# A four-layer graph network: the last neighbour sum as a dense product over a transposed byte matrix, and an iota read from PSUM

## The edit

In the first pass the fp32 iota is copied once into a PSUM bank, and `onehots` reads it there in place of the bf16 row in SBUF; `onehots2` is left as it was. The last gather pass, its index table `dst_by_src`, its DVE, PE and ACT parts and the 98 end gathers go. In their place:

- He is computed ahead of the projection; the projection writes to `AG`, SP stores it to `node_table` and loads it back with rows paired (`(m p e) d -> p m (e d)`), so that block K = 2m + e holds the nodes 256m + 2p + e, and ACT and DVE split it in three terms.
- SP reads the byte matrix by a transposing DMA of 16-bit elements: for column pair m (256 bytes wide) and 1792 rows (896 for the virtual rows) it lands 128 partitions x 1792 words, of which the low and the high bytes are two tiles. Three such blocks are held (`RAWP`). ACT or DVE casts one byte of each word (stride two) to a bf16 tile of the ring of five; ACT has five of eight tiles.
- PE first sums the virtual rows (98 tiles of 896 columns, six matmuls each), which are turned and split in three terms too, then for each of 7 groups of 1792 source nodes multiplies 98 tiles and 7 one-hot tiles that DVE makes from `row_f`, which add the virtual rows' sums to their nodes.
- Block 3's MLP (two groups per column group), the turning of the sums and the last additions are written between the tiles. The loop is written out in full on each engine.

The diff, cut to its core:

```diff
+            iota_p = bank(7)[:, 0:P]
+            then(dve.tensor_copy(iota_p, iota_f[:, :]))
...
-                    t = dve.tensor_tensor(OH[:, s, d, :, 0:w], rowbc(iota_b[:, 0:w], KC),
+                    t = dve.tensor_tensor(OH[:, s, d, :, 0:w], rowbc(iota_p[:, 0:w], KC),
                                           bc(KEYS[:, d, bass.ds(q, KC)], [P, KC, w]), ALU.is_equal)
...
+        TILE = [(0, K) for K in range(NJ)] + [(g + 1, K) for g in range(NJ // (2 * GT)) for K in range(NJ + NV)]
+        ON_ACT = [K < NJ and n % 8 in (0, 2, 3, 5, 7) for n, (_, K) in enumerate(TILE)]
...
             table_out(1)
-            gather_pass(same_src, order_idx, runs, N4, NIT)
...
+            sp.wait_ge(sem("table_out"), TP + 16)
+            sp.dma_start(AG.rearrange("p (m y) -> p m y", y=2 * D), table.rearrange("(m p e) d -> p m (e d)", p=P, e=2)).then_inc(sem("pair_table"), 16)
...
+            sp.wait_ge(sem("terms"), UE + NG2)
+            for b, (g, m) in enumerate(PAIR):
+                if b >= 3:
+                    for n in pair_tiles(b - 3):
+                        if ON_ACT[n]:
+                            sp.wait_ge(sem("conv_a"), A_AT[n])
+                        else:
+                            sp.wait_ge(sem("conv_d"), D_AT[n])
+                rows = adj_pairs[NP:NP + NV * P, m * P:(m + 1) * P] if g == 0 else adj_pairs[(g - 1) * 2 * QW:g * 2 * QW, m * P:(m + 1) * P]
+                sp.dma_start_transpose(RAWP[b % 3][:, 0:rows.shape[0]].unsqueeze(1), rows).then_inc(sem(f"ring_in{b % 3}"), 16)
+                if m == NJ // 2 - 1 and g >= 2:
+                    out_rows(g - 2)
+            out_rows(NG2 - 1)
...
-            gather_pass("fwd", N4 - NCH, 16 * NIT, 32, TP + 16)
-            runs_done(3)
-            pool.wait_ge(*dve_at("he_ready"))
-            ends(AG, runs64, endrow[1], 2 * NG)
...
+            for K in range(NJ):
+                n = FIRST[0, K]
+                made(n)
+                for t in range(3):
+                    for h, c, w in ((0, 0, 512), (1, 512, NV * P - 512)):
+                        m = pe.matmul(PS[h * D:(h + 1) * D, 0:w], TERMS[t][:, K * D:(K + 1) * D], RINGE[n % NR][:, c:c + w],
+                                      start=K == 0 and t == 0, stop=K == NJ - 1 and t == 2, skip_group_check=True)
+                m.then_inc(sem("ring_free"), 1)
+            for g in range(NG2):
+                for K in range(NJ + NV):
...
+                    made(n)
+                    stat = (lambda t: TERMS[t][:, K * D:(K + 1) * D]) if K < NJ else (lambda t: VT3[:, t, (K - NJ) * D:(K - NJ + 1) * D])
+                    products(stat, RINGE[n % NR], 2 * ((g + 1) % 2) * 512, 0, K == 0, K == NJ + NV - 1).then_inc(sem("ring_free"), 1)
...
+                if ON_ACT[n]:
+                    b = pair_of(n)
+                    act.wait_ge(sem(f"ring_in{b % 3}"), 16 * (RE // NR + b // 3 + 1))
+                    act.wait_ge(sem("ring_free"), RE + n + 1)
+                    raw = RAWP[b % 3].bitcast(U8).rearrange("p (s e) -> p s e", e=2)
+                    w = NV * P if g == 0 else 2 * QW
+                    act.copy(RINGE[n % NR][:, 0:w], raw[:, 0:w, K % 2]).then_inc(sem("conv_a"), 1)
...
-            project(QE, make_e, lambda g: dve.tensor_scalar(group(T, g), zo, 1.0, None, ALU.mult))
-            dve.sem_inc(sem("t_ready"), 1)
-
             then(dve.tensor_tensor(v3(Hn), bc(vin[:, :], [P, NJ, D]), rowbc(w1row[:, :], NJ), ALU.mult))
             then(dve.scalar_tensor_tensor(Hn[:, :], Hn[:, :], 0.0, AG[:, :], ALU.max, ALU.add))
+            project(QE, make_e, lambda g: dve.tensor_scalar(group(AG, g), zo, 1.0, None, ALU.mult))
+            dve.sem_inc(sem("t_ready"), 1)
...
+                        dve.wait_ge(sem("ring_free"), RE + n + 1)
+                        dve.tensor_scalar(RINGE[n % NR], Zf[:, 0:2 * QW], srel[:, K - NJ:K - NJ + 1], None, ALU.is_equal).then_inc(sem("conv_d"), 1)
```

More of the change, by code:

```diff
@@ L592, in _, with out_rows @@
             table_out(1)
[L593 to L602 removed]
+            sp.wait_ge(sem("table_out"), TP + 16)
+            sp.dma_start(AG.rearrange("p (m y) -> p m y", y=2 * D), table.rearrange("(m p e) d -> p m (e d)", p=P, e=2)).then_inc(sem("pair_table"), 16)
+            def out_rows(g):
+                sp.wait_ge(sem("x_ready"), g + 1)
+                sp.dma_start(out[:, g * GW2:(g + 1) * GW2], X[:, g * GW2:(g + 1) * GW2]).then_inc(sem("out"), 16)
+            sp.wait_ge(sem("table_out"), TP + 16)
+            sp.wait_ge(sem("terms"), UE + NG2)
[11 more added lines that the diff above has]
+            out_rows(NG2 - 1)
             sp.wait_ge(sem("out"), 16 * NG2)
@@ L819, in project_pairs @@
                 products(NG2 - 1)
[L821 to L833, removed]
-                with pe.Fori(1 if beside is None else NG + 1, NIT) as it:
-                    for i in range(4):
-                        step(it, i, False)
-                back(3, n0 + (NCH - 1), n0 - 1)
             pe.wait_ge(*dve_at("consts"))
@@ L1457, in mlp @@
                     act.activation(HS[:, GW:2 * GW], bank(7)[:, 0:GW], ACT.Relu, bias=l3b1[:, 0:1]).then_inc(sem("hs_ready"), 1)
-            gather_pass(N4 - NCH, 2 * NIT, beside=mlp)
+            act.wait_ge(sem("pair_table"), 16)
+            for g in range(NG2 + 1):
+                if g < NG2:
+                    act.copy(cols(TERMS[0], g), cols(AG, g)).then_inc(sem("hi"), 1)
+                if g >= 1:
+                    act.wait_ge(sem("rest"), UE + g)
+                    act.copy(cols(TERMS[1], g - 1), REST[(g - 1) % 2]).then_inc(sem("mid"), 1)
@@ L1803, in _ @@
             then(dve.tensor_tensor(VAL, W1i, RN, ALU.add))
-            then(dve.tensor_tensor(W1, RN, own_s, ALU.mult))
-            for k in range(NV):
-                t = dve.tensor_reduce(srow_f[:, k:k + 1], W1[:, k * VW:min((k + 1) * VW, TILES)], AX.X, ALU.max)
-            then(t)
-            then(dve.tensor_copy(srow[:, :], srow_f[:, :]))
             for k in range(NV):
@@ new lines, in gather3 @@
+                e = ends_e[:, j:j + GT, :]
+                z = Z3S.rearrange("p (j d) -> p j d", d=K3)
+                hs = has[1][:, j:j + GT]
+                sp_ = span[1][:, j:j + GT]
+                if k == 0:
+                    then(dve.tensor_tensor(carried, rowbc(CRE[:, 0:NS], GT), bc(sp_, [P, GT, NS]), ALU.mult))
+                    then(dve.tensor_tensor(sums, e[:, :, 0:NS], bc(hs, [P, GT, NS]), ALU.mult))
+                    then(dve.tensor_tensor(sums, sums, carried, ALU.add))
@@ L2124 @@
+            for k in range(5):
+                finish(NG2 - 1, k)
 def kernel(**inputs):
```

336 lines of the change are left out of this document (205 added, 131 removed).

## The program it belongs to

```python
# block 0: maximum over neighbours (both directions), then a product
edge_features = neighbors * (1.0 + coef * ew[:, None])
pooled = jax.nn.relu(edge_features @ pool_w.T + pool_b)
agg = jax.ops.segment_max(pooled, all_dst, num_segments=x.shape[0])
# block 1: four layers of a graph convolution
agg = jnp.zeros_like(hw).at[dst].add(enorm * hw[src])
# block 2: a sum over the edges of a source node
h_x = relu(x @ W1.T); h_e = relu(edge_w[:, None] @ W2.T); h_mu = relu(mu @ W3.T)
cat_feat = jnp.concatenate([h_x[dst], h_e, h_mu[dst]], axis=1)
agg = jax.ops.segment_sum(cat_feat, src, num_segments=n_nodes)
agg = relu(agg @ W4.T)
return relu(h_x + h_mu + agg)
# block 3: sums, maxima and means of edge attributes per source node, then an MLP of two products
```

## Where the time went without the edit

| what | value |
|---|---|
| median of three runs | 13636.7 us |
| the profiled execution's own time | 13645.14 us |
| its span, first to last instruction | 13643.3 us |
| mean granted TensorE clock | 0.686 |
| busy, share of span: PE, DVE, ACT, POOL | 56%, 42%, 38%, 55% |
| bytes moved by DMA | 1712.19 MB, mean 125 GB/s |
| POOL's three large groups: gathers L626 (x3328), byte scatters L692 (x1664), record scatters L656 (x1664) | 3643.3, 1738.8, 1625.1 us busy |

### One profiled run, no edit

How to read it: one execution, slowest core, us unless ns; L and a number is a source line. 1 busy time by engine, 2 the same in 40 slices (tenths; PEclk the granted TensorE clock), 3 DMA queues, 4 the chain that set the end, 5 groups by cost and what they waited for, 6 DMA issues and landing times.

```text
span 13643.3 us, 225841 instructions
## 1 busy us (share of the span) xinstructions
PE 7701.3 (56%) x60690; PEld 5491.1 (40%) x60690; DVE 5790.5 (42%) x10211; ACT 5137.6 (38%) x8214; POOL 7536.0 (55%) x7181
## 2 busy tenths in 40 slices
PE   3333333358888845545530399999999994421111
PEld 2222222246666633434430255565665653311110
DVE  5555555546666634455430234434434443211112
ACT  0111111035555523412220388888888881100000
POOL 5888888777777775777777600000000004777777
PEclk6555555567777766656655699999999995555555
DMA  4444444323333389826630377676776762333332
GB/s 135 142 140 136 141 139 141 117 72 92 91 91 91 91 64 195 210 58 139 138 86 0 93 205 205 189 205 188 206 206 187 206 191 44 66 66 66 66 67 57
DMA packets 2566524, 1712.19 MB, mean 125 GB/s; under 512 B 1443526, under 2 KB 2379052, under 8 KB 2566020
## 3 DMA queue, kind: packets, MB, share of 16 engines
q1 hardware_dynamic: 2183220, 1216.73, 35.6%
q0 software_dynamic: 229568, 212.09, 7.2%
q10 hardware_dynamic: 153360, 277.67, 5.5%
HBM read 1148.08 MB, written 557.48 MB: 125 GB/s over the span
## 4 chain that ended last, share of the span: by engine, by line
POOL 50%; PE 25%; issue 19%; DVE 2%; DMA 2%; SPq 1%; POOLq 1%; ACT 0%; DVEq 0%; ACTq 0%
POOL G L626 25%; PE PS L1061 24%; POOL adj L692 12%; POOL records L656 11%; POOL AG L674 1%; SPq L494 1%; POOL EA L713 1%; DMA AG<-runs,endrow_src 0%; DMA G<-node_table,IDX 0%; PE PS L764 0%; POOLq L692 0%; DMA AG<-adj 0%; DMA dinv_n<-dinv 0%; PE PS L1089 0%; SPq L338 0%
## 5 line engine op out<-in xcount | busy, mean ns | idle before, releaser
L626 POOL DMA_INDIRECT G<-node_table,IDX x3328 | 3643.3, 1095 | 2121.6 <-issue 1103.8
L1411 ACT CAST AG<-AG 128x1792 bf16<-128x1792 uint8 x1176 | 1969.4, 1683 | 781.3 <-DMA AG<-adj 675.8
L1952 DVE CAST AG<-AG 128x1792 bf16<-128x1792 uint8 x1176 | 1286.4, 1094 | 1993.2 <-PE PS L1061 1537.9
L1061 PE MATMUL PS<-AG,T 128*64 128x512 bf16 (+1 forms) x17696 | 2050.3, 354 | 91.0 <-ACT AG L1411 62.7
L692 POOL DMA_INDIRECT adj<-OH,EA x1664 | 1738.8, 1045 | 654.2 <-issue 554.6
L656 POOL DMA_INDIRECT records<-RT,IDX x1664 | 1625.1, 977 | 530.6 <-issue 505.9
L721 POOL DMA_INDIRECT AG<-node_table,srow x28 | 32.1, 1147 | 2600.9 <-issue 2600.9
L1061 PEld LDWEIGHTS PS<-AG,T 128*64 128x64 bf16 x17696 | 1001.0, 110 | 766.7 <-ACT AG L1411 66.6
L1597 DVE TENSOR_TENSOR_SCAN S<-M,S,PS 128x512 f32<-128x512 bf16 x414 | 528.5, 1277 | 1711.5 <-PE PS L738 1707.9
L1061 PE MATMUL PS<-AG,RT 128*64 128x512 bf16 (+1 forms) x8848 | 1208.5, 353 | 0.0
L1150 ACT COPY R<-PS 128x512 f32<-128x512 f32 x416 | 243.9, 586 | 2520.5 <-PE PS L747 2520.5
(11 more groups left out here) (332 smaller groups left out, 14044.2 us busy)
## 6 DMA issues: line engine op xcount, KB each, us to landing
AG<-adj SPq DMA_DIRECT2D x2940, 224.0 KB, 2.9
adj<-Z ACTq DMA_DIRECT2D x105, 1568.0 KB
G<-records SPq DMA_DIRECT2D x624, 128.0 KB
M<-same_dst SPq DMA_DIRECT2D x416, 128.0 KB
fill_rows<-Z ACTq DMA_DIRECT2D x104, 512.0 KB, 2.6
G<-node_table,IDX POOLq DMA_INDIRECT x3328, 2.7
runs_l<-R SPq DMA_DIRECT2D x208, 256.0 KB
G<-fill_rows SPq DMA_DIRECT2D x208, 256.0 KB
```

The lines of the kernel that those rows point to most:

```text
L626: pool.indirect_dma_start(G[:, i, q * D:(q + 1) * D], None, table, bass.IndirectOffsetOnAxis(ap=IDX[:, i, q:q + 1], axis=0)).then_inc(sem( ...
L1061: m = pe.matmul(PS[h * D:(h + 1) * D, base + c:base + c + w], stat(t), rhs[:, h * QW + c:h * QW + c + w], start=start and t == 0, stop=Fal ...
L1411: act.copy(RING[i], RAW[i]).then_inc(sem("conv_a"), 1)
L1952: dve.tensor_copy(RING[i], RAW[i]).then_inc(sem("conv_d"), 1)
```

## Measured

Change in run time: -11.1%.

The changed kernel takes **12120.9 us** (median of 8 runs, 12095.2 to 12137.1) against 13637.6 for the kernel before (8 runs): ratio 0.8888, interval [0.8878, 0.8897]. The forecast was 12150, range 11950 to 12900. The profiled execution has a span of 12131.4 us and a time of its own of 12133.2, 12.3 over the median; before, the two spans compared are 13643.3 and 12131.4, so 1511.9 us went.

The account below looks back on a forecast made before the run. POOL was taken to bound the gather passes, PE the layers. Span 13643.3 less 339 (first part) and 1146 (second) gave 12158, then 12152 as a median, rounded to 12150 us; range 11950 to 12900.

Parts of the forecast that it names:

- First part: First gather pass: iota in PSUM stops one-hots holding POOL's gathers; gain 339 us, between 0 and 495.
- the term for the holders that stay: First gather pass: the scan and two multiplications still hold gathers; 0.75 us per chunk, between 0.5 and 1.0.
- Second part: Last stage: products on PE replace the last gather pass and end gathers; 2247 us before, gain 1146.
- virtual rows: Start of the last stage's product: 98 tiles of six matmuls each, with half blocks to bring; 70 us.
- MLP: Last stage: the MLP of the node sums on PE, 14 groups, half of 8.02 us each; 56 us.
- stalls: Last stage: waits of the tile ring and raw blocks, and code loading; 60 us, between 0 and 120.
- the price of a block: Last stage's transposing DMA: 1792 pieces of 256 bytes at ordinary-piece price; 2.03 us of engine time.
- hidden, at 78% of the engines' time: Last stage: the transposing DMA at 2.03 us per block stays behind PE, which needs 2.6 us per tile pair.
- Rival 1: Last stage: the DMA is the bound, deciding from 2.6 us per block; 12614 us at 4.06; chance 0.16.
- rival 2: First gather pass: one-hots still hold POOL despite the PSUM iota; 12489 us; chance 0.08.
- rival 3: Last stage: PE stays at 1.2 GHz; 13052 us; chance 0.05.
- rival 4: Last stage: the transposing DMA goes in small pieces, 10.5 us per block, making the kernel slower; 14981 us; chance 0.09.

Follow-up runs that it names:

- the run: Changed kernel with the projection written to `T` and He computed beside the table's store; 12094.2 us, ratio 0.8873.
- the one-term run: Changed kernel with PE multiplying by only the first of three terms in the seven column groups; 12095.9 us, ratio 0.8841.
- the plain read: Changed kernel, all three terms, with blocks read unturned by an ordinary DMA in the same 256-byte pieces; 12108.2 us, ratio 0.8850.
- the two runs on the iota: Changed kernel with the first pass's iota back in SBUF, 12474.5 us; kernel before with the PSUM iota alone, 13242.6 us.
- two small edits of the same kind: On the changed kernel, first-pass scan data read from PSUM (12034.0 us with the He edit), then two multiplications moved to ScalarE (11998.7 us).
- relieving both: Changed kernel with one term only in the column groups and blocks read unturned by an ordinary DMA; 12076.9 us, ratio 0.8822.
- the last kernel: Changed kernel with scan data in PSUM, He beside the table's store, and the first pass's two multiplications on ScalarE; 11998.7 us, ratio 0.8801.
- the one before it: Changed kernel with the first pass's scan data in PSUM and He beside the table's store; 12034.0 us, ratio 0.8831.

## Looking back

### Why the prediction was right, and which of its terms were off

**First part: right.** Forecast 339 us, measured 377. The gain by the removed hold was right; the term for the holders that stay was 0.75 us per chunk and is 10.56 - 9.99 = 0.57. The estimate's upper end let a quarter of all gathers meet a holder and pay 0.51 us. In the trace 321 of 1411 met one, 23%, but only the scan costs near that (0.41); a multiplication costs 0.16 to 0.20. The Trainium skill (SBUF — State Buffer, Who interferes with whom) has the rule that two SBUF inputs of DVE contend with GpSimd's reads; these runs agree, 1241, 1014, 980 and 944 ns as such instructions go one kind after another. By the inference in the same section, that such a product leaves descriptor generation alone, the gathers would not have been held; measured, they were, by 724 ns in the mean under a one-hot. Whether the hold falls on the reading of the indices from SBUF or on the writing of descriptors, no run here tells.

**Second part: the sum was right, two terms were not.** Gain forecast 1146, measured 1139.5. By the terms (the middle column is the prediction's):

| term | forecast | measured |
|---|---|---|
| He ahead of the table | 13.4 | 13.4 by the rows' length; 14 by the run |
| store, load back, split, first block | 15.4 + 15.4 + 15.3 + 4 = 50.1 | 16.3 + 13.9 + 16.3 + 4.6 = 51.1 |
| virtual rows | 70 | 86.8 |
| products of seven groups | 834 | 834, and 46 of stalls |
| MLP | 56 | 14 x 4.35 = 61 |
| transposes, tail | 18 | 7 + 7.5 |
| stalls | 60 | 46, and 17 more in the virtual rows |

The virtual rows' time is from the first product at 11088.7 to the first of the column groups at 11175.5; there the weight loads wait 21.9 us for ACT's casts, which wait for half blocks. The products are the forecast's own 7 x 119.2, and the 46 of stalls are what the other terms leave of the stage's 1042.7 (86.8 + 834 + 61 + 7 + 7.5 = 996.3), so the table doesn't test that split. All stalls together (63 with the virtual rows' excess, 60 forecast) had no row behind them in the prediction; that they agree is luck.

**The step that failed: the price of a block.** I took 2.03 us of engine time, from 43.57 MB in 64.2% of the time, that is, by bytes; it is 2.52. The same row gave 24.4 ns per packet, 2.73 us per block, but neither reading is the price of a piece of 256 bytes. The packets of that stretch (5450 to 5750 us, queue q1) are a mixture: 113771 of 256 bytes take 18.8 ns in the mean, 7040 of 2048 bytes 128. By the first a block is 2.11 us, near what I took. What failed is the step from that stage to this one: pieces of the same size take 22.5 ns here. The typical piece is as short as there, 96% of them take 18 or 19 ns (99% there), but the few long ones hold 23% of the time (5% there). So "hidden, at 78% of the engines' time" became 91%, a block took 4.9 us from issue to landing in the median (nine of ten between 4.0 and 6.2) rather than 3 to 4, and the casts waited for blocks instead of for PE. Rival 1, the DMA as the bound from 2.6 us per block on, stayed away by 0.08 us per block; by the one-term run the pace of the blocks, 130.6 us per group, even lies beside PE's 128.9. "Hidden" was wrong too: from 2.52 to 2.31 us, both under 2.6, the plain read takes 28 us off the stage. By the page alone, the Trainium skill (DMA: Bandwidth & Descriptors, Latency and other measured facts) has 261 GB/s for such a transfer; here 459 KB in 2.52 us are 182 GB/s. The Trainium skill (Advanced Engine Details and Errata, X-Bar Transpose) has turning as fast as an ordinary DMA; this case's 22.5 against 20.6 ns are within 9% of that.

**Smaller misses.** The MLP's term counted 7, 2 and 7 matmuls by their mean durations; the earlier trace rows holds 7, 4 and 14 per group, which overlap (8 of 994 ns lie in 6.7 us), and their busy time is 8.4 us per group, not 8.02. Half of that, 4.2, is near the 4.35 measured; the 448-column ones went from 0.84 to 0.44 us busy each as the granted clock went from 0.50 to 1.00. The lower end of the range is 11936 by its own terms, not 11950, and 12900 stands for a block of 4.8 us, not 5.1; neither changes anything. The ring's casts were as forecast: ACT 1683 ns, DVE 1094 despite the stride, one-hots 1152 (bound 2.0).

**The other rivals.** The one-hots (rival 2) fell by the two runs on the iota. The clock (rival 3) was at 0.98 in the mean of the first 75 us of products and at 1.00 behind them. Small pieces (rival 4) don't occur: 629242 packets hold 160.83 MB, 256 bytes each.

**Open.** A block takes 4.9 us to land when its engine time is 2.5. Queueing is the smaller part: of the blocks between 11200 and 12000 us, the 20 that were issued with no other in flight landed after 4.4 us in the mean, the 129 issued behind two others after 5.0. What the 4.4 us consist of, and what makes a few pieces long, is not known.

### What to carry to other kernels

When an engine that should be alone is slow in one loop and not in its twin, set the durations of one instruction in both beside what the other engines run at its start; that gave a gain of 377 us for one copy of an iota, and two small edits of the same kind gave 115 more in the pass. Price a DMA with small pieces by the piece, and from packets of that very size: a mean over a mixture is no piece's price. Even then leave room, as the same 256 bytes cost 18.8 ns in one stage and 20.6 to 22.5 in another. When a stage is rebuilt so that another engine carries it, ask what the second bound is: here PE's work (128.9 us per group) and the pace of the blocks (130.6) lay side by side, and relieving either alone gave 27 or 28 us where relieving both gave 69.

### What the hardware showed beyond what I expected

- One DVE stream in PSUM instead of SBUF frees POOL's indirect DMAs (with no two-stream instruction left, 944 ns in the mean of 1410), and the DVE instruction doesn't get slower (681 against 685 ns; scan 1271 to 1276 either way).
- ScalarE's traffic on SBUF did not hold them: 2085 of its instructions lie in the pass of the last kernel, 421 in that of the one before it, and the gathers got shorter.
- A piece of 256 bytes costs 20.6 to 21.1 ns of a DMA engine when read plainly and 22.2 to 22.5 when turned on the way; from 22.5 I estimate 182 GB/s of turned bytes at a full share (169 to 175 were seen).
- Casts of bytes with a stride of two run at the speed of packed ones on both engines (1683 and 1094 ns for 1792 columns).
